# Loop heads of four engines moved to the start of an instruction fetch block in a four-layer graph network kernel

**Profile.** How to read it: one execution, slowest core, us unless ns; L and a number is a source line. 1 busy time by engine, 2 the same in 40 slices (tenths; PEclk the granted TensorE clock), 3 DMA queues, 4 the chain that set the end, 5 groups by cost and what they waited for, 6 DMA issues and landing times. The chain is left out here.

```text
span 9742.5 us, 114498 instructions
## 1 busy us (share of the span) xinstructions
PE 5145.8 (53%) x21780; PEld 3865.2 (40%) x21781; DVE 5382.4 (55%) x12276; ACT 1988.7 (20%) x4673; POOL 3918.8 (40%) x3974
## 2 busy tenths in 40 slices
PE   0455155545553745553925563817666666666423
PEld 0455134334432633332824343704444444443223
DVE  4766367757661254463155561155888558884723
ACT  0000044234311200011212210202344023430101
POOL 0278287357503357501137703212555035550033
PEclk9999977777775867675967775958888788887757
DMA  3122344234302723301723303814665045650025
GB/s 112 60 88 77 39 113 121 49 102 122 87 6 84 253 79 100 75 4 49 285 62 101 92 5 103 272 42 130 179 184 173 25 133 180 180 163 25 0 69 171
DMA packets 618465, 1020.83 MB, mean 105 GB/s; under 512 B 220197, under 2 KB 385674, under 8 KB 609578
## 3 DMA queue, kind: packets, MB, share of 16 engines
q0 software_dynamic: 197216, 489.93, 19.3%
q1 hardware_dynamic: 390539, 496.36, 15.9%
q10 hardware_dynamic: 30528, 32.52, 1.0%
HBM read 927.20 MB, written 90.46 MB: 104 GB/s over the span
## 5 line engine op out<-in xcount | busy, mean ns | idle before, releaser
L669 POOL DMA_INDIRECT l_hgt_ep_g<-l_hgt_tkm,l_hgt_ep_ix x832 | 918.9, 1104 | 678.1 <-PE l_hgt_ep_out L745 473.8
L669 POOL DMA_INDIRECT l_gat_ep_g<-l_gat_th,l_gat_ep_ix x832 | 933.4, 1122 | 240.1 <-issue 235.9
L745 PE MATMUL l_hgt_ep_out<-l_hgt_ep_g,l_hgt_ep_here 128*126 128x288 f32 x1664 | 603.8, 520 | 517.1 <-DVE l_hgt_ep_g L880 489.7
L745 PEld LDWEIGHTS l_hgt_ep_out<-l_hgt_ep_g,l_hgt_ep_here 128*126 128x126 f32 x1664 | 374.2, 236 | 690.7 <-issue 582.6
L745 PE MATMUL l_gat_ep_out<-l_gat_ep_g,l_gat_ep_here 128*126 128x264 f32 x1664 | 613.8, 530 | 4.2 <-issue 3.7
L465 POOL DMA_INDIRECT recs<-place_stage,place_pos x400 | 492.7, 1232 | 278.3 <-DVEq L454 157.3
L1872 DVE TENSOR_TENSOR f_moe_experts_yb<-f_moe_experts_py,f_moe_experts_b2s 128x256 f32<-128x256 f32 x208 | 88.3, 425 | 717.1 <-PE f_moe_experts_py L1855 702.6
L719 PE MATMUL l_hgt_ep_found<-l_hgt_q_q,l_hgt_ep_hot 125*128 x1664 | 457.9, 423 | 42.2 <-issue 29.1
L1718 POOL IOTA f_moe_route_io<- 1x56 f32 (+2 forms) x4 | 0.7, 170 | 1177.3 <-ACTq L92 1177.3
L1824 POOL DMA_INDIRECT f_moe_experts_xg<-f_moe_tx,f_moe_tok x208 | 196.8, 946 | 684.9 <-PE f_moe_experts_px L1836 620.1
L669 POOL DMA_INDIRECT l_ep_g<-l_table,l_ep_ix x416 | 423.9, 1019 | 120.0 <-issue 113.5
(11 more groups left out here) (565 smaller groups left out, 12275.6 us busy)
## 6 DMA issues: line engine op xcount, KB each, us to landing
l_hgt_ep_hot<-locrow SPq DMA_DIRECT2D x208, 256.0 KB, 4.4
f_moe_experts_w1b<-in_L_ffn_w SPq DMA_DIRECT2D x32, 1024.0 KB, 5.3
f_moe_experts_w2b<-in_L_ffn_w SPq DMA_DIRECT2D x32, 1024.0 KB, 7.2
f_moe_experts_w1b<-in_L_ffn_w SPq DMA_DIRECT2D x64, 512.0 KB
f_moe_experts_w2b<-in_L_ffn_w SPq DMA_DIRECT2D x64, 512.0 KB
f_moe_experts_w1b<-in_L_ffn_W SPq DMA_DIRECT2D x56, 512.0 KB
f_moe_experts_w2b<-in_L_ffn_W SPq DMA_DIRECT2D x56, 512.0 KB
l_gat_ep_hot<-locrow SPq DMA_DIRECT2D x104, 256.0 KB
```

What stands on the lines that cost most here:

```text
L669: gp.indirect_dma_start(g[:, b % 4, j, 0:W], None, table, bass.IndirectOffsetOnAxis(ap=ix[:, b, j:j + 1].bitcast(U32), axis=0)).then_inc(s ...
L745: pe.matmul(out[:, t % 4, 0:WO], here[:, b % 2, t, :], g[:, b, t, F:F + WO], start=True, stop=True).then_inc(s_out, 1)
```

**Timings so far.**

- time, median of 3 runs: 9745.14 us (9725.02 to 9761.71)
- profiled execution, its own time: 9744.2 us
- span of the profile: 9742.5 us
- busy: PE, PEld: 5145.8 us (53%), 3865.2 us (40%)
- busy: DVE, ACT, POOL: 5382.4 us (55%), 1988.7 us (20%), 3918.8 us (40%)
- mean granted TensorE clock: 0.788
- instruction queues q8, q14: 63 and 119 packets, 1.03 and 0.97 MB

**Computes.**

```python
h = x @ Wn.T + bn
e = edge_attr @ We.T + be
xj = h[src].reshape(-1, H, C)
ee = e.reshape(-1, H, C)
a = jax.nn.leaky_relu(jnp.sum((xj + ee) * attn, axis=-1), NEG_SLOPE)
m = jax.ops.segment_max(a, dst, num_segments=N)
a = jnp.exp(a - m[dst])
denom = jax.ops.segment_sum(a, dst, num_segments=N)
a = a / (denom[dst] + 1e-16)
msg = (xj * a[..., None]).reshape(-1, H * C)
out = jax.ops.segment_sum(msg, dst, num_segments=N)
```

**Patch.** Every loop that `each` and `piped` open now names a head slot: on the vector engine, ScalarE, GpSimd and SyncE the loop's first instruction is loaded at slot 0 of a fetch block (256 instruction slots), padded ahead of it, with at most one taken branch on entering the loop. TensorE's loops are left where they were. The vector engine's loop of the "ee" stage also carries a hint: at the top of every iteration it announces its closing branch.

```diff
+def loop(eng, start, end, hint=False):
+
+
+    e = eng.engine
+    return eng.bass.Fori(start, end, engines=[e], hint_back_edge=hint, head_slot={} if e == mybir.EngineType.PE else {e: 0})
+
+
 def each(eng, count, body, unroll=2, peel=False):
...
-    with eng.Fori(int(peel), count // unroll) as k:
+    with loop(eng, int(peel), count // unroll) as k:
...
-def piped(eng, count, stages, unroll=4):
+def piped(eng, count, stages, unroll=4, hint=False):
...
-    with eng.Fori(first // unroll, last // unroll) as k:
+    with loop(eng, first // unroll, last // unroll, hint) as k:
...
             elif kind == "ee":
                 piped(v, NCH, [now(score), add(4), now(scan), add(5), now(scan_back), add(6), now(less), add(7), now(weighed_here(0)), add(0),
-                               now(weighed_here(1)), add(1), now(weighed_here(2)), add(2), now(weighed_here(3)), add(3)])
+                               now(weighed_here(1)), add(1), now(weighed_here(2)), add(2), now(weighed_here(3)), add(3)], hint=True)
```

**Forecast.** GpSimd was taken to bound the third graph stage, the vector engine the typed stage. A 20 us gain, 10 us entry cost and nothing from the hint net about 10 us less: 9735 us, range 9660 to 9820.

**After the run.** Run time went up by 0.93%.

| | before | changed |
|---|---|---|
| time, median | 9743.08 us | 9839.57 us (9818.85 to 9846.53) |
| ratio to the kernel before | | 1.0093, 95% interval 1.008 to 1.0107 |
| span of the profile | 9742.5 us | 9816.2 us |
| instruction packets on q14 | 119 (0.97 MB) | 266 (2.18 MB) |

The changed kernel is 0.93% slower by the ratio, which is taken over all fast runs (one of the ten of the kernel before, at 10433.89 us, was slow); the medians stand about 96 us apart and the two profiles 73.7 us. Busy times of all engines moved by less than 1%: the loss is idle time.

A forecast was written before the change was run, and what follows sets the result against it.

The forecast's parts named there:

- The trace before shows next to nothing to win: At closing branches of loops, long issue waits once per iteration were hardly seen; the hint in the third graph stage buys nothing.
- Entering the aligned loops costs about 10 us, mostly behind other engines: At entries of aligned loops: at most one jump each, mostly hidden behind other engines, estimated to cost 10 us.
- The strongest way to end slower is a fetch at the entry of some 40 stages, half of 6.6 us each, 130 us, 9875 us: At aligned loop entries on the path: some 40 stages each pay a fetch, 130 us in all; slower had chance 0.17.
- The 6.6 us wait: Longest of four issue waits before the experts' result, 14.4 us in all; half of it priced a fetch per entry.
- 20 us from lone waits and from hidden stalls of SyncE's loops: Estimated gain of 20 us from single long issue waits, like those before the experts' result, and SyncE's hidden loop stalls.

**Why the prediction was wrong.**

The main cause: the change moved the vector engine's loop heads to slot 0 of the next 256-slot block. In the dense stages those heads stand close together: the trace records 58 instructions from the head ahead to the jump into the first layer's output projection. Instructions come in packets of 8192 bytes; that one packet holds half a block, 128 slots, fits the counts that follow. A stream that starts at slot 0 and jumps to the next block before it has left the first half skips the packet in between: after 124 recorded instructions such an entry took 2.78 us from the jump to the loop's first instruction, after 130 it took 0.56 us. The packet at the target then starts only 1 us or more behind the jump, and the vector engine stands still for 2.3 to 5.1 us. Its waits on issue at the `rows` copies of the dense stages, where the entries lie, sum to 80.3 us after the change (8.1 us in the kernel before), a rise of 72.2 us beside a rise of the span of 73.7 us. The two are not a full account: all waits on issue of the vector engine rose by 108.3 us, so part of them was hidden. With the vector engine's loops alone aligned the kernel was 85 us slower; with the three other engines' loops alone, ratio 1.0002; aligned to 128 slots in place of 256, ratio 1.0005.

- **"The trace before shows next to nothing to win." Right.** No run won time. From first gather to last, the third layer's edge stage took 554.3 us before and 556.5 us after, the first typed edge stage 818.1 and 813.4 us. The kernel with the hint alone ran at 1.001 (0.9998 to 1.0022).
- **"Entering the aligned loops costs about 10 us, mostly behind other engines." This is the step that failed.** It had no row behind it; with the vector engine's loops alone aligned the kernel was 85 us slower, so most of it did not hide behind other engines. In the first layer's output projection the vector engine worked without a gap across the loop's entry: in the kernel before the copy at the entry started 0.34 us after the start of the instruction ahead of it, in the changed one 3.18 us after. 23 of the 27 entries stall one after another. When each of those loops was cut into two aligned ones, the kernel lost another 110 us, 4.1 us per added entry.
- **"The strongest way to end slower is a fetch at the entry of some 40 stages, half of 6.6 us each, 130 us, 9875 us." This was the mechanism**, at a chance of 0.17. Its size was 96 us, not 130: 23 dense entries carry most of it, at about 3.2 us each (74 us over 23), and leaving the loops over node tiles unaligned brought the kernel back to 24 us over. That half of 6.6 us comes so near to this is luck. The 6.6 us wait, at the experts' result, is of another kind: no instruction packet stands in the DMA view from 4806.5 to 4814 us of the kernel before, which holds it. It does not follow the alignment either. The waits at the experts' result were 34.4 us with no loop aligned and the hint alone, and 12.0 us with the loops other than the node-tile ones aligned:

```profile
DVE f_moe_experts_yb L1879 <- issue: 34.4, 7, 6.8
```

```profile
DVE f_moe_experts_yb L1879 <- issue: 12.0, 4, 6.7
```

- **"20 us from lone waits and from hidden stalls of SyncE's loops." Not there.** The longest lone wait that it named was no instruction fetch, and aligning the loops of ScalarE, GpSimd and SyncE gave a ratio of 1.0002 (0.9988 to 1.0016).

The Trainium skill, page "Runtime: NRT & Kernel Launch", section "Instruction fetch mechanics", says that an engine fetches its instructions in order, in blocks of 16 KiB, and that a taken branch out of the two blocks that it holds costs a fetch. The trace agrees on the fetch at the jump: a packet starts 2.1 us before the delayed copy. The size differs here: the packets on the vector engine's queue are 8192 bytes, a jump into the very next 16 KiB block already stalled, and aligning to half the block took the loss away. The measurement decides.

What stays open: the 24 us that are left when only the edge, expert, counting and placing loops are aligned. That kernel's trace shows waits of 4.2 to 6.9 us on issue at the vector engine's entries into the digits, placing and typed edge loops, which would fit, but no run took them alone. The two entries into the typed edge loops have no such wait in the changed kernel, so the 24 us are not simply a part of its loss. Why some entries wait 2.6 us and others 4.6 to 5.1 us is known in part. In both kinds the loop's first instruction follows the start of its packet by 1.8 to 2.0 us; but the packet starts 1.0 us behind the jump into the first layer's output projection and 3.7 us behind the first jump into `l_hgt_mp`. What holds it back there was not measured. That the skipped packet, not merely the longer jump, is the cause rests on the kernel aligned to 128 slots (ratio 1.0005), where the jumps were halved as the skips stopped, and on the two entries after 124 and 130 recorded instructions, whose jumps are almost equally long.

**What to carry to other kernels.**

Before moving code, ask what the instruction stream does between the old and the new place: in these runs padding that was jumped over cost some 0.4 us while the target lay in the packet that would have come next, and 2.3 to 5.1 us of a bare stall where a whole packet was skipped. A long loop whose trace shows a stall at the closing branch may gain from an aligned head; no run here had one, so that is not shown. A kernel of many short loops, with one engine busy without gaps through the entry, pays at every entry and gets nothing back.

A term without a row is where a forecast breaks. A price per entry times the number of entries on the path should be bounded before it is called small, and a wait that is taken as the bound should first be shown to be of the same kind: a stall for instructions has an instruction packet in the DMA view beside it.

**What the runs showed of the hardware that was not expected.**

The vector engine's taken branch into the adjacent 8192-byte packet left 0.38 us of idle time; into one further on, 2.9 us at the same loop, with the packet starting about 1 us behind the jump and the next one 2.5 us later. In the changed kernel an entry after 124 recorded instructions took 2.78 us from jump to first instruction and one after 130 took 0.56 us, though both jump to the same kind of slot. More instruction traffic by itself did nothing that could be told from zero: 203 packets in place of 119, the added ones all for loops of other engines, at a ratio of 1.0002.
